# Gates in groups of 32, a gated sum on two more engines, and the entry of a state space layer as five stages behind the tiles

## The chip, the cores and the metric

One core of a Trainium2 chip runs the whole kernel as one program. The metric is device time in microseconds (us), the median of three runs. A profile of one more execution gives every instruction's start and duration on each engine: TensorE (PE; its weight loads are PEld), VectorE (DVE), ScalarE (ACT), GpSimd (POOL) and SyncE (SP). A name with q (SPq, ACTq, POOLq) is the engine's own sequence of DMA issues and waits.

## The reference

Eight images of 128 channels and 64 x 64 points give 32768 nodes of 128 values. The model has two layers. In each, a convolution is followed by a graph attention over 524288 edges, whose result picks, for each node, two of four experts:

```
agg    = sum over incoming edges of alpha * h[src]          # 16 values a node
scores = layernorm(agg) averaged over 4 heads               # 4 values a node
w      = softmax of the two largest scores, 0 for the others
x      = x + sum_e w[e] * expert_e(norm(x))                 # the gated sum
```

The second layer's convolution is a state space model (Mamba-2). Its entry is, for each node, with n1 and n2 normalisations over the 128 channels:

```
xs = n2(n1(x)) * ln_w + ln_b
dt = softplus(W_dt . xs + dt_bias)        # 32 rows
```

Both xs and dt go to memory; the scan over them, an exit and the second attention follow.

## The kernel before

The program runs its stages one after the other, each a block in which every engine has its own list of instructions, ended by a barrier. Three of the stages matter here.

The second block of `attention` (from L1196) runs once in each layer: gates, then the gated sum. GpSimd fetches one row of totals for each of 256 blocks of 128 nodes by indirect DMA (L1295). VectorE first prepares what edges carry over from one partition to the next (to L1421). Then `group(q)` (L1428) computes the gates `gt` of 64 blocks (`GROUP`, L922) in 59 VectorE instructions, with four turns of ScalarE (`act_turn`, a full handover each time). A tile is 512 nodes, four blocks; there are 64 tiles and 16 to a group. SyncE loads a tile's four expert outputs (`yin`, 1 MB) and x (`xin`) into one of three buffers (`AHEAD`); the load of tile t+3 waits until tile t is copied out (`added`). `blend(t)` on VectorE (L1484) multiplies each block's four expert outputs by their gates and adds them up: 16 instructions. TensorE adds x (a product of 512 columns with the identity) and the four transposed blocks (L1314, L1317) in one of two banks `mixP`. `leave(t)` on ScalarE copies the sum out (L1336) and SyncE stores it. `tiles` writes the order: group 0 first, then tile by tile, with the next group ahead of tile 4 of each group's 16.

`mamba_in` (L1502) is a program of its own behind it. SyncE loads x again, 64 tiles of 512 nodes. Each tile passes five stages that `lagged` (L155) keeps one step apart, in the order 3, 1, 2, 0, 4 on each engine: n1 mean and centring, n1 variance and scaling, n2 mean and centring, n2 variance and scaling (with the affine step), and the step sizes. In one step TensorE does five products of 512 columns (L127 and L131 twice each, L1556), ScalarE two squares (L140), two roots of two instructions each (L145, L147) and four instructions of the softplus (L1569 to L1575), VectorE two centrings (L136), two scalings (L151), the affine step (L1590) and the softening (L1594). All that TensorE needs in a step was made in the step before. GpSimd issues the stores of xs and dt and waits for each to land.

Of the kernel before, what the change touches and what calls it, by code (L numbers as in the profile page):

```python
# [30 lines left out]
class Flag:  # L31


    def __init__(self, sem): self.sem=sem
# [64 lines left out]
class Norm:  # L99


    def __init__(self, nc, room, name, mean_w, eps, source, arrived, dest, dest_free):
# [7 lines left out]
        self.mean=room.pb(name+"_mean",[P,T])  # L110
        self.var=room.pb(name+"_var",[P,T])
# [16 lines left out]
    def pe_var(self,pe,i,par):  # L128
        self.squared.of(pe,i)
        self.logged.before(pe,i,1)  # L130
        self.nc.tensor.matmul(self.var[:,:],self.mean_w,self.sq[:,par,:],start=True,stop=True).then_inc(self.spread.sem,1)  # L131
# [790 lines left out]
GROUP=64  # L922
# [102 lines left out]
def attention(nc, keep, src, dst, ad, table, rows_d, state_d, bgat, gamma, beta, eye, x, xn, w1, b1, w2, b2, ffn, x_out, beside=None, tag="g"):  # L1025
# [4 lines left out]
    with ExitStack() as ctx0:  # L1030
# [165 lines left out]
        with ExitStack() as ctx:  # L1196
# [7 lines left out]
            row=r.sb("row",[NF,10,P])  # L1204
# [30 lines left out]
            rowsP=r.pb("rowsP",[NF,4,P])  # L1235
            topsP=r.pb("topsP",[NF,P])
            colP=r.pb("colP",[P,2,32])
            movedP=[r.pb(f"movedP{k}",[P,2,HI]) for k in range(2)]
# [3 lines left out]
            part=r.sb("part",[P,2,BLOCKS,P])  # L1242
            xo=r.sb("xo",[P,2,T])
# [4 lines left out]
            blended,mixed,added=r.sem("blended"),r.sem("mixed"),r.sem("added")  # L1248
# [48 lines left out]
            def _(pe):  # L1297
# [4 lines left out]
                nc.tensor.matmul(topsP[:,:],tops[:,:],ident[:,:],start=True,stop=True).then_inc(pe_done,1)  # L1302
# [8 lines left out]
                for t in range(TILES):  # L1311
# [977 lines left out]
```

## Time and profile before

| what | value |
|---|---|
| median of 3 runs | 17989.77 us (17969.37 to 17993.69) |
| profiled execution | 17981.01 us, span 17979.5 us |
| VectorE busy in the span | 7920.9 us (44%) |
| ScalarE busy | 4027.1 us (22%) |
| GpSimd busy | 9760.8 us (54%) |
| gates and tiles, layer 0 | 7809.2 to 8362.4 us |
| entry of the state space layer | 8362.4 to 8903.4 us |
| gates and tiles, layer 1 | 17417.3 to the end |

Most of the span goes to the sorting and gathering of edges, which the change leaves alone. A share of the span says little about the three stages above: they are read one by one, by their own windows and timelines. In a timeline row, "x12" merges twelve instructions, and the brackets give the engine's idle time before the row and what ended it. The matrix products are of f32; the profile shows each as two records.

### The profile page before, as it was taken

The numbers are of one execution on the slowest core, as the hardware profiler recorded it, in microseconds if no ns is written. First come the engines' busy times: TensorE is split into PE (matmuls) and PEld (weight loads), VectorE is DVE, ScalarE is ACT, GpSimd is POOL, SyncE is SP. The second block draws the span as 40 slices with busy tenths as digits, with TensorE's granted clock in tenths as the row PEclk, the third lists the DMA queues.
The fourth block names the chain that finished last, engine by engine and source line by source line (L and its number), as shares of the span: only waits on it lengthen the run. The fifth ranks groups of instructions, "written<-read, shape, count | busy, mean of one in ns | idle before, by whom it ended". The sixth has DMA issues, their size and how long they took to land. (4 is left out here: it accounts for less than half of the span.)

```text
span 17979.5 us, 237539 instructions
## 1 busy us (share of the span) xinstructions
PE 7273.0 (40%) x86506; PEld 3911.3 (22%) x86506; DVE 7920.9 (44%) x12617; ACT 4027.1 (22%) x6749; POOL 9760.8 (54%) x10003
## 2 busy tenths in 40 slices
PE   0179701422112221125799999873222112221114
PEld 0123301211111111012255555331111011111112
DVE  9978589511111111147588888641111111111128
ACT  0123201211000111003665656551111001111000
POOL 0012588777777777771110101147777777777764
PEclk9589855666556666567899999986666566665556
DMA  1011211422222222235211111343222222222226
GB/s 47 0 51 43 78 37 15 104 65 61 57 54 58 61 61 59 53 102 181 69 49 47 49 47 49 122 132 70 61 61 61 54 58 57 61 61 57 54 57 220
DMA packets 949418, 1207.43 MB, mean 67 GB/s; under 512 B 371956, under 2 KB 587092, under 8 KB 929236
## 3 DMA queue, kind: packets, MB, share of 16 engines
q1 hardware_dynamic: 394036, 571.90, 9.8%
q10 hardware_dynamic: 225888, 444.68, 7.3%
q0 software_dynamic: 328768, 179.97, 7.3%
q8 instruction: 602, 9.86, 0.2%
q14 instruction: 124, 1.02, 0.0%
HBM read 672.45 MB, written 523.25 MB: 67 GB/s over the span
## 5 line engine op out<-in xcount | busy, mean ns | idle before, releaser
L963 POOL DMA_INDIRECT g_got<-table,g_ring x8192 | 8040.0, 981 | 2518.7 <-issue 2489.1
L1160 DVE TENSOR_TENSOR g_z<-g_gs,g_adm 128x512 f32<-128x512 f32 x64 | 44.0, 688 | 6003.3 <-DMA g_gs<-rows 6003.3
L1004 PE MATMUL g_ffn<-g_xn,g_w 128*128 128x512 f32 x1024 | 559.8, 691 | 3962.7 <-ACT g_hid L1018 3936.6
L1004 PE MATMUL g0s_turn<-g_xn,g_w 128*128 128x512 f32 x1024 | 557.3, 688 | 3309.5 <-ACT g0s_ei L1018 3308.3
L1116 ACT ACTIVATE g_low<-g_z 128x512 f32<-128x512 f32 x64 | 38.5, 601 | 6722.5 <-DVE g_z L1160 6710.6
L529 POOL DMA_INDIRECT m2b_got<-dst,k_blki x256 | 243.6, 951 | 2174.7 <-DVE m2b_le L541 2114.1
L1004 PEld LDWEIGHTS g_ffn<-g_xn,g_w 128*128 128x128 f32 x1024 | 191.9, 216 | 4284.5 <-ACT g_hid L1018 4189.7
L1004 PEld LDWEIGHTS g0s_turn<-g_xn,g_w 128*128 128x128 f32 x1024 | 190.4, 215 | 3630.2 <-ACT g0s_ei L1018 3561.0
L1295 POOL DMA_INDIRECT g_tot<-state,k_last_row x512 | 579.0, 1131 | 156.1 <-issue 156.1
L529 POOL DMA_INDIRECT cb_got<-dst,k_blki x256 | 251.0, 981 | 725.0 <-DVE cb_le L541 661.9
L909 POOL DMA_INDIRECT ad<-h_hs,k_start_row x512 | 502.7, 982 | 240.6 <-issue 150.6
L1023 DVE TENSOR_TENSOR g_y<-g_ffn,g_b 128x512 f32<-128x512 f32 x256 | 177.1, 692 | 988.6 <-PE g_ffn L1010 957.6
L1023 DVE TENSOR_TENSOR g_y<-g0s_turn,g_b 128x512 f32<-128x512 f32 x256 | 177.0, 692 | 953.3 <-PE g0s_turn L1010 924.4
L1181 DVE TENSOR_TENSOR_SCAN g_out<-g_low,g_out 128x128 f32<-128x128 f32 x1280 | 559.2, 529 | 2.2
L683 PE MATMUL c_eP<-c_kern,c_pick 128*128 128x512 f32 x1152 | 550.1, 606 | 10.6 <-DVE c_prod L771 3.1
L520 POOL IOTA cb_pid_i<- 128x128 int32 x1 | 0.2, 234 | 960.4 <-POOLq L466 960.4
L1782 PE MATMUL m_sg<-m_R,m_after 128*128 128x512 f32 x1024 | 511.1, 622 | 0.2 <-issue 0.2
L1010 PE MATMUL g0s_turn<-g_w,g0s_ei 128*128 128x128 f32 x4096 | 474.1, 277 | 54.0 <-ACT g0s_ei L1018 54.0
L1010 PE MATMUL g_ffn<-g_w,g_hid 128*128 128x128 f32 x4096 | 474.1, 277 | 54.0 <-ACT g_hid L1018 54.0
L1010 PEld LDWEIGHTS g0s_turn<-g_w,g0s_ei 128*128 128x128 f32 x4096 | 462.2, 192 | 106.7 <-issue 93.9
L1010 PEld LDWEIGHTS g_ffn<-g_w,g_hid 128*128 128x128 f32 x4096 | 462.1, 192 | 106.8 <-issue 93.9
L296 DVE TENSOR_TENSOR s_keys<-s_keys 128x1024 f32<-128x1024 f32 (+1 forms) x354 | 461.7, 1304 | 13.2 <-ACT s_keys L447 6.4
(437 smaller groups left out, 18327.7 us busy)
## 6 DMA issues: line engine op xcount, KB each, us to landing
g_got<-table,g_ring POOLq DMA_INDIRECT x8192
ffn<-g_y ACTq DMA_DIRECT2D x128, 1024.0 KB, 4.8
g_yin<-ffn SPq DMA_DIRECT2D x128, 1024.0 KB, 7.5
rows<-g_got SPq DMA_DIRECT2D x512, 192.0 KB, 1.9
g_gs<-rows ACTq DMA_DIRECT2D x64, 1536.0 KB, 6.3
state<-g_out ACTq DMA_DIRECT2D x64, 1536.0 KB, 5.4
h_x<-x SPq DMA_DIRECT2D x128, 256.0 KB
xn<-h_xn ACTq DMA_DIRECT2D x128, 256.0 KB
```

What stands on the lines that cost most here:

```text
L296: V.tensor_tensor(low_to,low(a),high(a),ALU.max if falls else ALU.min).then_inc(cmpd,1)
L529: pool.indirect_dma_start(self.got[:,par,k,:],None,self.dst_dram,bass.IndirectOffsetOnAxis(ap=self.keep.blki[:,c:c+1],axis=0)).then_inc(se ...
L683: nc.tensor.matmul(eP[k%3][:,:],picks[:,k,:],kern[:,par,:],start=True,stop=True).then_inc(spreadk,1)
L909: pool.indirect_dma_start(ad,bass.IndirectOffsetOnAxis(ap=keep.start_row[:,k:k+1],axis=0),hs[:,i%2,q,20:24],None).then_inc(sent[i%2],16)
L963: pool.indirect_dma_start(self.got[:,par,k,:],None,self.table,bass.IndirectOffsetOnAxis(ap=self.ring[:,par,k:k+1].bitcast(u32),axis=0)).th ...
L1004: TE.matmul(self.hP[:,f,:],self.w1[:,e,f*P:f*P+P],self.xs[:,par,:],start=True,stop=True).then_inc(self.up,1)
L1010: last=TE.matmul(self.oP[:,q%2,e*P:e*P+P],self.hid[:,e,f,q*P:q*P+P],self.w2[:,e,f,:],start=(f==0),stop=(f==1),skip_group_check=True)
L1023: self.nc.vector.tensor_tensor(self.y[:,par,q,:],self.oP[:,q%2,:],self.b2[:,:],ALU.add).then_inc(self.biased,1)
L1160: V.tensor_tensor(z[:,:,:],gs[:,par,:,16:20],adm[:,:,:],ALU.add).then_inc(shaped.sem,1)
L1181: ins=V.tensor_tensor_scan(out[:,par,1:C+1,f],low[:,:,h],out[:,par,1:C+1,f],0.0 if begin else out[:,1-par,C,f:f+1],ALU.mult,ALU.add)
L1295: pool.indirect_dma_start(tot[:,k,:],None,state_d,bass.IndirectOffsetOnAxis(ap=keep.last_row[:,k:k+1],axis=0)).then_inc(fetched[i],16)
L1782: TE.matmul(sg[c%2][:,:],after[:,:],R[:,c*16:c*16+16,:],start=True,stop=True).then_inc(segs.sem,1)
```

## The change

Groups: `GROUP` becomes 32, so there are eight groups of eight tiles; the next group comes ahead of tile 2 of each eight.

Gated sum: ScalarE multiplies experts 0 and 1 by their gates (`gate(t)`, eight copies of 128 columns into `pair`); VectorE does experts 2 and 3 (eight instructions); TensorE adds two pair blocks and the VectorE block for each of the four blocks of a tile. ScalarE's order is now `gate(t)`, `leave(t-1)`. Both layers have this.

Entry: in layer 0 the class `Entry` puts the five stages of `mamba_in` behind each tile on the same engines: after its work on tile t, each engine does, in the order 3, 1, 2, 0, 4, stage j of tile t-2-j, over 64 + 7 steps, all written out. x is read from `xo`, where `leave` put it; the loads, the second program and its barrier are gone. SyncE stores xs and dt of tile t-5 behind the load of tile t+3. The first and second means, variances and the step sizes use the five banks that the preparation used; the logarithm shares its tile with the square.

```diff
-        self.log=room.sb(name+"_log",[P,2,T])
+        self.log=self.sq
...
-GROUP=64
+GROUP=32
...
+class Entry:
...
+    ORDER=[3,1,2,0,4]
...
+    def step(self,t,stages):
+
+        for j in self.ORDER:
+            i=t-2-j
+            if 0<=i<TILES: stages[j](i,i%2)
...
+        sp.wait_ge(self.const,1)
+        for b in range(B): sp.dma_start(self.xs_out[:,b*PADT:b*PADT+2],self.zero[:,:]).then_inc(self.pads,16)
+    def store(self,sp,i):
+        if i<0: return
+        self.affine.of(sp,i)
+        at=i//TPI*PADT+i%TPI*T+2
+        sp.dma_start(self.xs_out[:,at:at+T],self.xs[:,i%2,:]).then_inc(self.xs_put[i%2],16)
+        self.softened.of(sp,i)
+        sp.dma_start(self.dt_out[:,i*T:(i+1)*T],self.dt[:,i%2,:]).then_inc(self.dt_put[i%2],16)
...
+    def tensor(self,pe):
+        n1,n2=self.n1,self.n2
+        def step_sizes(i,par):
+            self.affine.of(pe,i)
+            self.lined.before(pe,i,1)
+            self.nc.tensor.matmul(self.dP,self.wd[:,:],self.xs[:,par,:],start=True,stop=True).then_inc(self.stepped.sem,1)
+        return [lambda i,p:n1.pe_mean(pe,i,p),lambda i,p:n1.pe_var(pe,i,p),lambda i,p:n2.pe_mean(pe,i,p),lambda i,p:n2.pe_var(pe,i,p),step_sizes]
...
+    def scalar(self,act):
+        n1,n2,A=self.n1,self.n2,self.nc.scalar
+        def softplus(i,par):
+            self.stepped.of(act,i)
+            self.softened.before(act,i,2)
+            A.activation(self.lin[:,par,:],self.dP,ACT.Identity,bias=self.db[:,0:1]).then_inc(self.lined.sem,1)
+            self.lined.of(act,i)
+            A.activation(self.soft[:,par,:],self.lin[:,par,:],ACT.Abs).then_inc(self.sized.sem,1)
+            self.sized.of(act,i)
+            A.activation(self.soft[:,par,:],self.soft[:,par,:],ACT.Exp,scale=-1.0).then_inc(self.decayed.sem,1)
+            self.decayed.of(act,i)
+            A.activation(self.soft[:,par,:],self.soft[:,par,:],ACT.Ln,bias=1.0).then_inc(self.logged.sem,1)
+        return [lambda i,p:n1.act_square(act,i,p),lambda i,p:n1.act_root(act,i,p),lambda i,p:n2.act_square(act,i,p),lambda i,p:n2.act_root(act,i,p),softplus]
...
+    def vector(self,dve):
+        n1,n2,V=self.n1,self.n2,self.nc.vector
+        def scale(i,par):
+            n2.dve_scale(dve,i,par)
+            n2.normed.of(dve,i)
+            V.tensor_scalar(self.xs[:,par,:],self.xs[:,par,:],self.lw[:,0:1],self.lb[:,0:1],ALU.mult,ALU.add).then_inc(self.affine.sem,1)
+        def soften(i,par):
+            self.logged.of(dve,i)
+            if i>=2: dve.wait_ge(self.dt_put[par],i//2*16)
+            V.scalar_tensor_tensor(self.dt[:,par,:],self.lin[:,par,:],0.0,self.soft[:,par,:],ALU.max,ALU.add).then_inc(self.softened.sem,1)
+        return [lambda i,p:n1.dve_centre(dve,i,p),lambda i,p:n1.dve_scale(dve,i,p),lambda i,p:n2.dve_centre(dve,i,p),scale,soften]
...
+            bank=[r.pb(f"bank{k}",[P,T]) for k in range(5)]
...
             GT=GROUP//BLOCKS
-            def tiles(body, group):
+            AFTER=7
+            def tiles(body, group, more=0):
 
                 group(0)
-                for t in range(TILES):
+                for t in range(TILES+more):
                     if t%GT==GT//4 and t//GT+1<HI//GROUP: group(t//GT+1)
                     body(t)
+            m=Entry(nc,r,bank,moving[:,:,:,:].rearrange("p a b c -> p a (b c)"),rows10[:,0:8,:].rearrange("p (a b) c -> p a (b c)",a=2),xo,added,entry) if entry else None
...
             @block.sync
@@ -1274,15 +1389,21 @@
                 def load(t):
                     k=t%AHEAD
                     if t>=AHEAD:
-                        sp.wait_ge(blended,(t-AHEAD+1)*BLOCKS*EX)
+                        sp.wait_ge(gated,(t-AHEAD+1)*BLOCKS)
+                        sp.wait_ge(blended,(t-AHEAD+1)*BLOCKS*2)
                         sp.wait_ge(mixed,t-AHEAD+1)
                     sp.dma_start(yin[:,k,:,:],ffn[t*T:(t+1)*T,:].rearrange("(q p) f -> p q f",p=P)).then_inc(y_in[k],16)
                     sp.dma_start(xin[:,k,:],x[:,t*T:(t+1)*T]).then_inc(x_in[k],16)
                 for t in range(AHEAD): load(t)
+                if m: m.sync(sp)
                 for t in range(TILES):
                     sp.wait_ge(added,t+1)
                     sp.dma_start(x_out[:,t*T:(t+1)*T],xo[:,t%2,:]).then_inc(x_put[t%2],16)
                     if t+AHEAD<TILES: load(t+AHEAD)
+                    if m: m.store(sp,t-5)
+                if m:
+                    for t in range(TILES-5,TILES): m.store(sp,t)
+                    m.stored(sp)
...
-                for t in range(TILES):
+                if m: m.tensor_start(pe)
+                def mix(t):
                     if t>=2: pe.wait_ge(added,t-1)
                     pe.wait_ge(x_in[t%AHEAD],(t//AHEAD+1)*16)
                     nc.tensor.matmul(mixP[t%2][:,:],ident[:,:],xin[:,t%AHEAD,:],start=True,stop=False,skip_group_check=True)
                     for q in range(BLOCKS):
-                        pe.wait_ge(blended,(t+1)*BLOCKS*EX-(BLOCKS-1-q))
+                        pe.wait_ge(gated,t*BLOCKS+q+1)
+                        for e in range(2): nc.tensor.matmul(mixP[t%2][:,q*P:q*P+P],pair[:,t%2,q,e,:],ident[:,:],start=False,stop=False,skip_group_check=True)
+                        pe.wait_ge(blended,(t*2+1)*BLOCKS+q+1)
                         last=nc.tensor.matmul(mixP[t%2][:,q*P:q*P+P],part[:,t%2,q,:],ident[:,:],start=False,stop=True,skip_group_check=True)
                     last.then_inc(mixed,1)
+                for t in range(TILES+AFTER):
+                    if t<TILES: mix(t)
+                    if m: m.step(t,m.tensor(pe))
...
+                def gate(t):
+                    act.wait_ge(g_ready,t//GT+1)
+                    act.wait_ge(y_in[t%AHEAD],(t//AHEAD+1)*16)
+                    if t>=2: act.wait_ge(mixed,t-1)
+                    for q in range(BLOCKS):
+                        j=t*BLOCKS+q
+                        for e in range(2):
+                            last=nc.scalar.activation(pair[:,t%2,q,e,:],yin[:,t%AHEAD,q,e*P:e*P+P],ACT.Copy,scale=gt[:,e,j:j+1])
+                        last.then_inc(gated,1)
                 def leave(t):
                     act.wait_ge(mixed,t+1)
                     if t>=2: act.wait_ge(x_put[t%2],t//2*16)
+                    if m: m.n1.centred.before(act,t,2)
                     nc.scalar.copy(xo[:,t%2,:],mixP[t%2][:,:]).then_inc(added,1)
-                tiles(leave,group)
+                def tile(t):
+                    if t<TILES: gate(t)
+                    if 0<t<=TILES: leave(t-1)
+                    if m: m.step(t,m.scalar(act))
+                if m: m.scalar_start(act)
+                tiles(tile,group,AFTER)
...
+                    dve.sem_inc(g_ready,1)
                 def blend(t):
                     dve.wait_ge(y_in[t%AHEAD],(t//AHEAD+1)*16)
                     if t>=2: dve.wait_ge(mixed,t-1)
-                    for e in range(EX):
+                    for e in range(2,EX):
                         for q in range(BLOCKS):
                             j=t*BLOCKS+q
                             one_=yin[:,t%AHEAD,q,e*P:e*P+P]
                             to=part[:,t%2,q,:]
-                            if e==0: ins=V.tensor_scalar(to,one_,gt[:,e,j:j+1],None,ALU.mult)
+                            if e==2: ins=V.tensor_scalar(to,one_,gt[:,e,j:j+1],None,ALU.mult)
                             else:
-                                dve.wait_ge(blended,(t*EX+e-1)*BLOCKS+q+1)
+                                dve.wait_ge(blended,t*2*BLOCKS+q+1)
                                 ins=V.scalar_tensor_tensor(to,one_,gt[:,e,j:j+1],to,ALU.mult,ALU.add)
                             ins.then_inc(blended,1)
-                tiles(blend,group)
-
-
-PADT=TOK+2
-NDT=32
-def mamba_in(nc, x, lnw, lnb, wdt, dtb, ones, xs_out, dt_out, tag="m1"):
...
-            def load(i,par):
-                n1.centred.before(sp,i,2)
-                sp.dma_start(xt[:,par,:],x[:,bass.ds(i*T,T)]).then_inc(x_in[par],16)
-            paired(sp,TILES,load)
...
-        def _(pool):
-            xs_stores.start(pool)
-            dt_stores.start(pool)
-            with pool.Fori(0,B) as b:
-                with pool.Fori(0,TPI//2) as t:
-                    for par in range(2):
-                        i=b*TPI+t*2+par
-                        affine.of(pool,i)
-                        pool.dma_start(xs_out[:,bass.ds(b*PADT+(t*2+par)*T+2,T)],xs[:,par,:]).then_inc(xs_stores.sems[par],16)
-                        softened.of(pool,i)
-                        pool.dma_start(dt_out[:,bass.ds(i*T,T)],dt[:,par,:]).then_inc(dt_stores.sems[par],16)
-                        xs_stores.landed(pool,i,par)
-                        dt_stores.landed(pool,i,par)
+                def tile(t):
+                    if t<TILES: blend(t)
+                    if m: m.step(t,m.vector(dve))
+                if m: m.vector_start(dve)
+                tiles(tile,group,AFTER)
...
-    def attend(l,x,x_out,beside=None):
+    def attend(l,x,x_out,beside=None,entry=None):
...
-        attend(0,x1,x2,lambda room: Ordering(nc,room,a["edges1"],src[1],dst[1],keep[1]))
-        mamba_in(nc,x2,a["lnw"],a["lnb"],a["wdt"],a["dtb"],a["c_ones"],xs,dt)
+        attend(0,x1,x2,lambda room: Ordering(nc,room,a["edges1"],src[1],dst[1],keep[1]),
+               (a["lnw"],a["lnb"],a["wdt"],a["dtb"],a["c_ones"],xs,dt))
```

## Rows read from the trace of the kernel before

**Rows 1.** Windows, a stretch each: engines' busy us, granted clock, DMA share, GB/s
```profile
core 0: us, PE busy (x) PEld busy (x) DVE busy (x) ACT busy (x) POOL busy (x), PEclk, DMA share, GB/s
7809.20:8362.40 553.20, 216.65 (x682) 120.37 (x682) 420.81 (x1339) 46.58 (x82) 284.62 (x257) 0.65 0.56 188
8362.40:8903.40 541.00, 360.44 (x640) 121.80 (x640) 238.10 (x387) 389.06 (x641) 68.25 (x128) 0.84 0.24 70
17417.30:17979.50 562.20, 218.68 (x682) 120.63 (x682) 421.01 (x1339) 46.60 (x82) 295.03 (x257) 0.65 0.55 185
17847.00:17979.00 132.00, 86.11 (x278) 49.20 (x278) 112.14 (x449) 16.39 (x28) 0.00 (x0) 0.73 0.86 304
```

**Rows 2.** Timeline, head of layer 0's gate stage: start us, us, engine, line, operation
```profile
7809.89 0.94 POOL L1295 DMA_INDIRECT g_tot<-state,k_last_row  x1 [0.36 <-issue]
...
7847.72 0.29 DVE L1421 TENSOR_SCALAR g_hasbrk<-k_hasf 128x256 f32<-128x256 f32 x1
...
7888.77 0.94 POOL L1295 DMA_INDIRECT g_tot<-state,k_last_row  x1 [0.30 <-issue]
...
7891.28 0.44 DVE L1431 TENSOR_TENSOR g_m<-g_tot,g_hasbrk 128x256 f32<-128x256 f32 x1 [43.27 <-DMA g_tot<-state,k_last_row]
```

**Rows 3.** Timeline, VectorE, one group of gates in layer 1, first to last
```profile
17810.37 0.42 DVE L1431 TENSOR_TENSOR g_m<-g_tot,g_hasbrk 128x256 f32<-128x256 f32 x1
...
17813.34 1.23 DVE L1437 TENSOR_TENSOR g_big<-g_tot,g_x 128x1024 f32<-128x1024 f32 x1 [0.96 <-ACT g_x L1326]
...
17838.10 0.23 DVE L1472 TENSOR_TENSOR g_cmp<-g_sc 128x64 f32<-128x64 f32 x1
...
17846.78 0.43 DVE L1483 TENSOR_TENSOR g_g<-g_ex,g_cmp 128x256 f32<-128x256 f32 x1
```

**Rows 4.** Timeline: one tile on VectorE (layer 1), two sums on TensorE (layer 0)
```profile
17847.24 0.87 DVE L1492 TENSOR_SCALAR g_part<-g_yin,g_g 128x128 f32<-128x128 f32 x4
17848.03 3.23 DVE L1495 SCALAR_TENSOR_TENSOR g_part<-g_yin,g_g,g_part 128x128 f32<-128x128 f32 x12
...
8331.39 2.08 PE L1317 MATMUL g_mixP<-g_eye,g_part 128*128 128x128 f32 x8 [0.54 <-DVE g_part L1495]
...
8335.38 1.28 PE L1317 MATMUL g_mixP<-g_eye,g_part 128*128 128x128 f32 x8 [0.21 <-DVE g_part L1495]
```

**Rows 5.** DMA issues of the page: KB each, median us to landing
```profile
g_yin<-ffn SPq DMA_DIRECT2D x128, 1024.0 KB, 7.5
```

**Rows 6.** Timeline, one step of the entry: TensorE, ScalarE, VectorE
```profile
8606.44 1.98 PE L131 MATMUL m_n_var<-m_n_sq,m_mw 128*128 128x512 f32 x4 [3.03 <-ACT m_n_sq L140]
...
8606.82 0.66 ACT L1569 ACTIVATE m_lin<-m_dP,m_db 32x512 f32<-32x512 f32 x1
...
8608.83 0.63 ACT L1575 ACTIVATE m_soft<-m_soft 32x512 f32<-32x512 f32 x1
8609.37 0.66 ACT L145 ACTIVATE m_n_log<-m_n_var,m_eps 128x512 f32<-128x512 f32 x1
...
8613.60 1.23 ACT L140 ACTIVATE m_n_sq<-m_n_cen 128x512 f32<-128x512 f32 x2 [1.67 <-DVE m_n_cen L136]
8614.73 0.66 ACT L1569 ACTIVATE m_lin<-m_dP,m_db 32x512 f32<-32x512 f32 x1
...
8609.58 0.68 DVE L1594 SCALAR_TENSOR_TENSOR m_dt<-m_lin,m_soft 32x512 f32<-32x512 f32 x1 [3.34 <-ACT m_soft L1575]
8611.09 0.69 DVE L151 TENSOR_TENSOR m_xs<-m_n_cen,m_n_rstd 128x512 f32<-128x512 f32 x1 [0.83 <-POOLq L64]
```

**Rows 7.** Groups of instructions by form, ScalarE: busy us, mean ns
```profile
L1326 ACT ACTIVATE g_one<-g_one,g_eps 128x64 f32<-128x64 f32 x8 | 2.8, 348 | 141.8 <-DVEq L1349 141.8
```

**Rows 8.** Timeline, TensorE, one burst of small products of the experts
```profile
15999.79 5.08 PE L1010 MATMUL g_ffn<-g_w,g_hid 128*128 128x128 f32 x44
```

**Rows 9.** Timeline, from layer 0's last tile to the entry's first product
```profile
8358.15 0.59 ACT L1336 COPY g_xo<-g_mixP 128x512 f32<-128x512 f32 x1 [3.35 <-PE g_mixP L1317]
...
8376.83 2.04 PE L127 MATMUL m_n_mean<-m_x,m_mw 128*128 128x512 f32 x2 [18.71 <-DMA m_x<-x]
```

More of the change, by code:

```diff
@@ L99, with __init__ @@
 class Norm:
-    def __init__(self, nc, room, name, mean_w, eps, source, arrived, dest, dest_free):
+    def __init__(self, nc, room, name, mean_w, eps, source, arrived, dest, dest_free, var=None, var_free=None, mean=None):
         self.nc,self.eps,self.mean_w=nc,eps,mean_w
@@ L1023, in vector, with __init__, free, sync @@
             self.nc.vector.tensor_tensor(self.y[:,par,q,:],self.oP[:,q%2,:],self.b2[:,:],ALU.add).then_inc(self.biased,1)
-def attention(nc, keep, src, dst, ad, table, rows_d, state_d, bgat, gamma, beta, eye, x, xn, w1, b1, w2, b2, ffn, x_out, beside=None, tag="g"):
+PADT=TOK+2
+NDT=32
+class Entry:
+    ORDER=[3,1,2,0,4]
+    def __init__(self, nc, r, bank, x1, lin, x, added, given):
+        self.nc=nc
+        self.lnw,self.lnb,self.wdt,self.dtb,self.ones,self.xs_out,self.dt_out=given
+        self.x1=x1
+        self.xs=r.sb("xs",[P,2,T])
+        self.mw=r.sb("mw",[P,P])
+        self.wd=r.sb("wd",[P,NDT])
+        self.lw=r.sb("lw",[P,1])
+        self.lb=r.sb("lb",[P,1])
+        self.db=r.sb("db",[NDT,1])
+        self.eps=r.sb("eps2",[P,2])
+        self.zero=r.sb("zero",[P,2])
+        self.lin=lin
+        self.soft=r.sb("soft",[NDT,2,T])
+        self.dt=r.sb("dt",[NDT,2,T])
+        self.dP=bank[4][0:NDT,:]
+        self.w_in,self.const,self.pads=r.sem("w_in"),r.sem("const"),r.sem("pads")
+        self.xs_put,self.dt_put=r.pair("xs_put"),r.pair("dt_put")
+        self.affine,self.stepped,self.lined,self.sized,self.decayed,self.logged,self.softened=r.flags("affine stepped lined sized decayed logged softened")
+        self.n1=Norm(nc,r,"n1",self.mw[:,:],self.eps[:,0:1],lambda i,par:x[:,par,:],lambda e,i,par: e.wait_ge(added,i+1),lambda i,par:x1[:,par,:],
+                     lambda e,i,par: self.n2.centred.before(e,i,2),bank[1][:,:],None,bank[0][:,:])
+        def free(e,i,par):
+            if i>=2: e.wait_ge(self.xs_put[par],i//2*16)
+            self.stepped.before(e,i,2)
+        self.n2=Norm(nc,r,"n2",self.mw[:,:],self.eps[:,1:2],lambda i,par:self.x1[:,par,:],lambda e,i,par: self.n1.normed.of(e,i),lambda i,par:self.xs[:,par,:],
+                     free,bank[3][:,:],None,bank[2][:,:])
+    def step(self,t,stages):
+        for j in self.ORDER:
+            i=t-2-j
+            if 0<=i<TILES: stages[j](i,i%2)
+    def sync(self,sp):
+        for d,s in ((self.mw[:,:],self.ones),(self.wd[:,:],self.wdt),(self.lw[:,:],self.lnw),(self.lb[:,:],self.lnb),(self.db[:,:],self.dtb)):
+            sp.dma_start(d,s).then_inc(self.w_in,16)
+        sp.wait_ge(self.const,1)
[7 more added lines that the diff above has]
+        sp.dma_start(self.dt_out[:,i*T:(i+1)*T],self.dt[:,i%2,:]).then_inc(self.dt_put[i%2],16)
+    def stored(self,sp):
+        sp.wait_ge(self.pads,16*B)
+        for s in self.xs_put+self.dt_put: sp.wait_ge(s,TILES//2*16)
+    def tensor_start(self,pe):
+        self.n1.pe_start(pe)
+        self.n2.pe_start(pe)
+        self.stepped.start(pe)
+        pe.wait_ge(self.w_in,80)
+    def tensor(self,pe):
[5 more added lines that the diff above has]
+        return [lambda i,p:n1.pe_mean(pe,i,p),lambda i,p:n1.pe_var(pe,i,p),lambda i,p:n2.pe_mean(pe,i,p),lambda i,p:n2.pe_var(pe,i,p),step_sizes]
+    def scalar_start(self,act):
+        self.n1.act_start(act)
+        self.n2.act_start(act)
+        for f in (self.lined,self.sized,self.decayed,self.logged): f.start(act)
+        act.wait_ge(self.const,1)
+        act.wait_ge(self.w_in,80)
+    def scalar(self,act):
[11 more added lines that the diff above has]
+        return [lambda i,p:n1.act_square(act,i,p),lambda i,p:n1.act_root(act,i,p),lambda i,p:n2.act_square(act,i,p),lambda i,p:n2.act_root(act,i,p),softplus]
+    def vector_start(self,dve):
+        V=self.nc.vector
+        self.n1.dve_start(dve)
+        self.n2.dve_start(dve)
+        self.affine.start(dve)
+        self.softened.start(dve)
+        V.memset(self.eps[:,0:1],1e-6)
+        V.memset(self.eps[:,1:2],1e-5)
+        V.memset(self.zero[:,:],0.0).then_inc(self.const,1)
+        dve.wait_ge(self.w_in,80)
+    def vector(self,dve):
[9 more added lines that the diff above has]
+        return [lambda i,p:n1.dve_centre(dve,i,p),lambda i,p:n1.dve_scale(dve,i,p),lambda i,p:n2.dve_centre(dve,i,p),scale,soften]
@@ L1030, in attention @@
+def attention(nc, keep, src, dst, ad, table, rows_d, state_d, bgat, gamma, beta, eye, x, xn, w1, b1, w2, b2, ffn, x_out, beside=None, entry=None, tag="g"):
     with ExitStack() as ctx0:
@@ L1234, in attention @@
             gt=r.sb("g",[P,4,HI])
[L1235 to L1238, printed above, removed]
+            bank=[r.pb(f"bank{k}",[P,T]) for k in range(5)]
+            rowsP=bank[0][0:NF,:].rearrange("p (a b) -> p a b",b=P)
+            topsP=bank[1][0:NF,0:P]
+            colP=bank[2][:,0:64].rearrange("p (a b) -> p a b",b=32)
+            movedP=[bank[3+k][:,:].rearrange("p (a b) -> p a b",b=HI) for k in range(2)]
             AHEAD=3
@@ L1247, in attention @@
             x_put=r.pair("x_put")
-            blended,mixed,added=r.sem("blended"),r.sem("mixed"),r.sem("added")
+            gated,blended,mixed,added=r.sem("gated"),r.sem("blended"),r.sem("mixed"),r.sem("added")
+            g_ready=r.sem("g_ready")
             p_in=r.sem("p_in")
```

103 lines of the change are left out of this document (9 added, 94 removed).

## The prediction

> **What bounds the kernel now.** I read the stage windows first [rows 1]. The change lies in three of them: the gates and tiles of layer 0 (553.2 us), the entry of the state space layer (541.0 us, to 8903.4), and the gates and tiles of layer 1 (562.2 us, to the end). In none is an engine full: VectorE has 421 of 553 us, ScalarE 389 of 541 us. So waits set these stages, and I read each one's timeline.
>
> At the head of a gate stage the first group of 64 blocks waits for its fetches [rows 2]: GpSimd issues one every 1.25 us, the sixty-fourth at 7888.77, and VectorE, done with its preparation at 7848.0, starts at 7891.28, 82.1 us into the stage. One group of gates then takes VectorE 36.9 us [rows 3]. The tiles: VectorE needs 4.1 us for one (4 products at 0.22, 12 at 0.27) [rows 4], but 28 of them in a row took 132 us, 4.7 each [rows 1]: a load takes 7.5 us to land [rows 5] and only three are on the way.
>
> In the entry the reader follows one tile step [rows 6]. It repeats every 7.91 us (8606.82 to 8614.73) and ScalarE's own order sets it: four root instructions from 8609.37, a wait of 1.67 us until VectorE has scaled and centred, two squares, then the softplus. TensorE's five products of the next step start at 8606.44, beside the softplus. That cover is what the change touches.
>
> **The change, part by part.** *Groups of 32.* Thirty-two fetches less on the head: group 0 starts 40.0 us earlier, at 42.2 us. A group's 59 VectorE instructions keep their fixed part: 256 columns take 0.42, 1024 take 1.23, 64 take 0.23 us [rows 3], so about 0.16 each plus 1.04 ns a column, and about 0.03 between. With 59 x 0.18 and 1.4 for ScalarE's four turns, 12 us stay and 24.9 halve: 24.4 us by this, 24.2 added up by operation; I take 24.2. Eight are 194 us against 148. Group 1 still needs sixty-four fetches, for which I allow 3 us more beside VectorE's work: it starts at 85 us in both layers (66.4 after group 0, two tiles, a wait) and ends at 109. Later fetches (32 x 1.25 = 40 us) hide behind the 60 us and more that eight tiles and a group take; without that cover they would cost what is missing of 40.
>
> *The gated sum.* Two of four experts go to ScalarE as eight copies of 128 columns with a scale. None stands in the trace: 64 columns with a pointer take 0.348 [rows 7], 512 take 0.66 [rows 6], so 128 about 0.39, less 0.09 of overlap (0.63 long, next after 0.54 [rows 6]): 0.31 each, 2.5 us a tile; bounds 0.25 and 0.40. VectorE falls to 0.87 + 1.07 = 1.95 us. TensorE gets 12 small products instead of 4: 0.22 us each in a long burst at the full level (44 records, two to a product, in 5.08 us [rows 8]), 0.49 at the low one (8 records in 2.08 us, the last some 0.38 long [rows 4]).
>
> The Trainium skill's "ScalarE: Activation LUTs", section Rules for kernel authors, sends a multiply to VectorE, not ScalarE. The trace agrees on price (0.31 against 0.22 [rows 4, 6, 7]), and that page's pointer figures, one per copy, would make 0.29 of it, 2.4 us a tile by estimate.
>
> *Layer 1.* ScalarE now copies tile t out only behind the gating of tile t+1, and the load of t+3 hangs on that copy. After a group (time 0): copy of t-1 at 1.8, copy of t at 6.6 (its sum is ready then). From there loads run in two chains, each copy + 0.5 for the store's issue + 6.5 to 7 to land + 2.5 gating + 0.6 copy, 10.5 per two tiles. So tile t+2 is gated from 8.8, t+4 from 19, t+6 from 29.3, t+7 from 35.2; VectorE begins the next group at 37.2 and ends it at 61.6 with ScalarE's first turn. Two tiles, group 1 to 109, six cycles of 61.6 to 479, six last tiles and their copy 30, store and end 3.4 (8358.15 + 0.59 to 8362.4 [rows 1, 9]): 512 us against 562, **50 us gained**. Bounds: landings of 8 make cycles of 65 and gain 26; tiles at the 4.1 us that VectorE needed alone gain 92.
>
> *Layer 0: the entry's five stages behind each tile.* The order on each queue decides. VectorE blends tile t+1 behind the softening of the step before, which waits for ScalarE's last softplus instruction; TensorE sums t+1 ahead of its step's products. What ran beside the softplus now runs after it. From its end E: softening holds VectorE to E + 0.65; four products at 0.22 and the first of the second round: the first block is whole at E + 1.8 (ScalarE's pair of it at E + 0.7). Block 0 and nine more products at 0.22: 4.05. The first variance product, about 1.06 [rows 6]: 5.2. Root to next softplus, 8609.37 to 8614.73, is 5.36 [rows 6]; about 0.3 of it was VectorE waiting for GpSimd's store queue (8611.09), which is gone: 10.3. Softplus 2.64 (8606.82 to 8608.83 + 0.63): a period of **12.9 us**. At the low level the sum ends at 6.7, the variance takes 2.04 (8376.83 [rows 9]): **16.5**. ScalarE's gating (to E + 2.4) and copy (to 3.0) hide in its wait for the variance, at 5.2; uncovered they would cost their 3.0. The other four products, 0.9 each, hide behind ScalarE's roots and squares. I take the middle, 14.7: tiles ran at a mean granted clock of 0.73, the stage of the entry at 0.84 [rows 1]; the levels are 2.4 and 1.2 GHz, and the sum follows on a stretch in which TensorE waits some 4 us. Always full and always low through the sum are the bounds.
>
> The sum from 7809.2: 109 to the end of group 1; steps 2 to 5, an estimate of some 7 to 12 each as the stages join, 39; 58 full periods 853; groups 2 to 7, which nothing covers, 6 x 24.2 = 145; seven draining steps, at most 7.7 each, 36; stores and exit 4: 1186 us. Before: 553.2 + 541.0 = 1094.2. **92 us lost**, though the start of the second program (8358.74 to the first product at 8376.83 [rows 9]) is saved in it.
>
> *At nothing.* The 64 loads of x fall away. Stores of xs and dt go from GpSimd's to SyncE's queue: behind their waits (scaled, then softened, a period later) stand the next store of x and the next load, which still gets over a period of lead, 14 us or more, against 7.5 to land; uncovered, up to 7.5 a tile. New waits (the copy on the first centring, xs on its store, ScalarE on the gates) are met a period earlier or by the same group. GpSimd has only fetches. Shared log and bank tiles add no instruction.
>
> **Sum:** +92 - 50 = +42 on the profiled 17981.0 us (span 17979.5): **18023 us**, 0.23% more. The median of the runs shown, 17989.8, lies 8.8 above the profiled one.
>
> **The rivals.** *A, forecast: the period lies near the middle.* 14.0 to 15.4 makes 17982 to 18064. Chance 0.46.
>
> *B, the clock stays up: faster.* Place: the twelve products ahead of each variance. If TensorE runs them at the full level, the period is 12.9 and 58 x 1.8 = 104 us fall away: 17919. Below a period of 14.0 the kernel begins to gain, below 13.35 by over 0.2%. For it: the entry's granted clock of 0.84, with 67% busy [rows 1]. Against it: the longer wait before every sum. Chance 0.22.
>
> *C, the sum always at the low level.* 58 x 1.8 more: 18127. For it: 0.73 in the tiles, and the entry's first product of 512 columns, after a wait, ran at the low level [rows 9]. The Trainium skill's "TensorE: Matmul & The Clock Gate", section Loop structure matters more than you think, says that the loop nest decides whether matmuls stay warm, and that waits between bursts lose it; by it this order of queues is the bad one, and the mean clocks [rows 1] agree that bursts with waits are not all at the full level. Chance 0.18.
>
> *D, layer 1's loads are not the limit.* With 92 us gained there and 14.7 in layer 0: 17981, no change. For it: VectorE and ScalarE need 2 to 3.1 us a tile; against it the copy behind the gating in the program's order. Chance 0.14.
>
> **How the numbers follow.** 0.2%, 36 us, is about what a measurement of this kernel can tell from no change. Faster by more: nearly all of B and a little of A and D: 0.23. Within: the lower half of A and most of D: 0.30. Slower: the upper half of A and all of C: 0.47. The range reaches to B and C, which hold their periods' bounds, with some of layer 1's: 17905 to 18130; A alone, with layer 1's bounds, 17950 to 18080.
>
> **What would show it.** The last softplus instruction, one tile to the next, 14.7 us apart outside groups, and ScalarE waiting for the variance product, about 2 to 4 us in each; a stage of 1186 us from 7809 and the next at about 8995; VectorE's share there about a half. In layer 1, 61 us from one group's first instruction to the next, ScalarE's gating waiting for loads, a stage of 512 us. Twelve-product bursts at 2.7 us say B, at 5.9 us C. Wrong would be: periods near 11, where ScalarE's own work alone would set them (7.91 - 1.67 + 3.1 = 9.3 us of instructions, and that wait), groups of 30 us or more, or a stage in which SyncE's loads come late.

## The result and the profile after

The changed kernel takes 18032.5 us against 17986.5 us of the kernel before (medians of 8 runs each on one chip): ratio 1.0024, 95% interval 1.0014 to 1.0034, slower by 46 us. The forecast was 18023 us, 42 us more.

The stage windows (columns as in [rows 1]), layer 0 from its gates to the start of the state space layer's core, then layer 1:

```profile
core 0: us, PE busy (x) PEld busy (x) DVE busy (x) ACT busy (x) POOL busy (x), PEclk, DMA share, GB/s
7808.30:8978.60 1170.30, 692.30 (x2346) 412.28 (x2346) 558.25 (x1446) 589.14 (x1250) 251.45 (x257) 0.79 0.35 107
17486.40:18041.20 554.80, 290.78 (x1706) 233.58 (x1706) 322.13 (x1059) 198.80 (x610) 254.85 (x257) 0.78 0.59 188
```

Layer 0 took 553.2 + 541.0 us and takes 1170: 76 more. Layer 1 took 562.2 and takes 554.8: 7 less. Between the two the stages that the change leaves alone took 6 us less, and layer 0 began 0.9 us earlier: 62 us more in this one span, against 46 in the medians.

The timeline of one step of layer 0, which answers to [rows 6] and, for the sum, to [rows 4]:

```profile
8401.40 0.63 ACT L1110 ACTIVATE g_soft<-g_soft 32x512 f32<-32x512 f32 x1
8401.93 2.43 ACT L1467 ACTIVATE g_pair<-g_yin,g_g 128x128 f32<-128x128 f32 x8
8402.06 0.68 DVE L1131 SCALAR_TENSOR_TENSOR g_dt<-g_row,g_soft 32x512 f32<-32x512 f32 x1 [3.25 <-ACT g_soft L1110]
...
8402.66 0.97 PE L1439 MATMUL g_mixP<-g_eye,g_pair 128*128 128x128 f32 x4 [3.79 <-ACT g_pair L1467]
...
8403.84 0.79 PE L1441 MATMUL g_mixP<-g_eye,g_part 128*128 128x128 f32 x2 [0.21 <-DVE g_part L1638]
...
8404.42 1.06 PE L1439 MATMUL g_mixP<-g_eye,g_pair 128*128 128x128 f32 x4
...
8406.70 0.61 PE L1439 MATMUL g_mixP<-g_eye,g_pair 128*128 128x128 f32 x4
...
8407.37 1.88 PE L133 MATMUL g_bank<-g_n_sq,g_mw 128*128 128x512 f32 x4
8408.43 0.69 ACT L147 ACTIVATE g_n_sq<-g_bank,g_eps 128x512 f32<-128x512 f32 x1 [3.61 <-PE g_bank L133]
...
8412.38 1.23 ACT L142 ACTIVATE g_n_sq<-g_n_cen 128x512 f32<-128x512 f32 x2 [1.36 <-DVE g_n_cen L138]
...
8415.53 0.63 ACT L1110 ACTIVATE g_soft<-g_soft 32x512 f32<-32x512 f32 x1
```

The softplus's last instruction comes 14.1 us after the one before here (13.9 to 15.4 us over the stage, outside groups). Behind it stand softening and blending on VectorE, then the sum on TensorE, and only then the first variance; ScalarE waits 3.61 us for it. The windows of three stretches of the same step show the sum's clock:

```profile
8402.20:8403.80 1.60, 0.97 (x4) 0.67 (x4) 1.60 (x7) 1.60 (x7) 0.00 (x0) 0.74 0.13 31
8403.80:8407.50 3.70, 3.66 (x21) 3.67 (x22) 0.77 (x3) 1.03 (x3) 0.00 (x0) 0.65 0.48 102
8407.50:8409.50 2.00, 2.00 (x6) 0.83 (x5) 0.00 (x0) 1.03 (x2) 0.00 (x0) 1.00 0.94 316
```

TensorE came from a wait of 3.8 us; the sum was granted 0.65. Its early blocks ran at the low level (the second: 1.06 us for two products) and its last at the full one (0.61 us), and behind it all is at the full one.

In layer 1 a group (VectorE's timeline, first and last instruction; [rows 3]) and the tiles behind it (timeline of ScalarE and of the loads; [rows 5, 9]):

```profile
17694.10 0.29 DVE L1573 TENSOR_TENSOR g_m<-g_tot,g_hasbrk 128x128 f32<-128x128 f32 x1
...
17717.09 2.43 ACT L1467 ACTIVATE g_pair<-g_yin,g_g 128x128 f32<-128x128 f32 x8
...
17718.41 0.29 DVE L1625 TENSOR_TENSOR g_g<-g_ex,g_cmp 128x128 f32<-128x128 f32 x1
...
17719.89 2.44 ACT L1467 ACTIVATE g_pair<-g_yin,g_g 128x128 f32<-128x128 f32 x8
17720.02 0.34 SPq L1401 DMA_DIRECT2D out_x<-g_xo  x1
...
17720.47 0.38 SPq L1395 DMA_DIRECT2D g_yin<-ffn  x1
...
17726.34 1.02 DVE L1635 TENSOR_SCALAR g_part<-g_yin,g_g 128x128 f32<-128x128 f32 x4 [3.62 <-DMA g_yin<-ffn]
```

A group takes 24.6 us. Two of the tiles that are loaded by then follow 2.8 us apart; most of the others wait for loads, VectorE 172 us in 48 of the 64 tiles.

### The profile page after: what moved, and what is told of

The parts are those of the page before. It is cut to its first block and busy times, and to the rows that moved or that the text cites. A ratio compares the mean times of both kernels' runs of the same rounds, so it can differ in the third digit from the quotient of the medians.

```text
span 18041.2 us, 240694 instructions
## 1 busy us (share of the span) xinstructions
PE 7445.7 (41%) x88554; PEld 4187.9 (23%) x88554; DVE 7722.6 (43%) x12057; ACT 4334.7 (24%) x7804; POOL 9619.4 (53%) x9875
## 5 line engine op out<-in xcount | busy, mean ns | idle before, releaser
L1439 PE MATMUL g_mixP<-g_eye,g_pair 128*128 128x128 f32 x2048 | 416.0, 339 | 605.1 <-ACT g_pair L1467 605.1
L1416 POOL DMA_INDIRECT g_tot<-state,k_last_row x512 | 505.6, 988 | 156.2 <-issue 156.2
L685 PE MATMUL c_eP<-c_kern,c_pick 128*128 128x512 f32 x1152 | 550.0, 606 | 10.6 <-DVE c_prod L773 3.1
L1439 PEld LDWEIGHTS g_mixP<-g_eye,g_pair 128*128 128x128 f32 x2048 | 369.3, 251 | 694.1 <-ACT g_pair L1467 670.3
```

The costliest lines, as they stand in the source:

```text
L685: nc.tensor.matmul(eP[k%3][:,:],picks[:,k,:],kern[:,par,:],start=True,stop=True).then_inc(spreadk,1)
L1416: pool.indirect_dma_start(tot[:,k,:],None,state_d,bass.IndirectOffsetOnAxis(ap=keep.last_row[:,k:k+1],axis=0)).then_inc(fetched[i],16)
L1439: for e in range(2): nc.tensor.matmul(mixP[t%2][:,q*P:q*P+P],pair[:,t%2,q,e,:],ident[:,:],start=False,stop=False,skip_group_check=True)
```

## The experiments

"Layer 0" is the stretch from its gates to the state space layer's core (1170 us in the changed kernel, 1094 before), "layer 1" the last stage (555, 562). The kernel before ran beside each set on the same chip, and "faster than before" is against it. A total also holds the stages that an edit leaves alone. The longest behind layer 0, the state space layer's core, does the same instructions in every kernel and took 2425 to 2483 us in their profiled executions (one kernel, further down, lies outside). So a difference of some tens of us is read from the stage that was edited, not from the total.

**Entry apart.** `Entry` is not passed; the old `mamba_in` follows.

> The changed kernel with the state space layer's entry back in a program of its own; groups of 32 and the split gated sum stay. Theory O (order): layer 0's 75 us are lost because the entry's steps stand behind the tiles on every queue. Then layer 0's gates and tiles take about what layer 1's take after the change (555 us), the entry 541 us as before, together 1096 instead of 1169 us: about 17960 us (17940 to 17985), a little faster than the kernel before. Rival G (the split sum or the small groups themselves cost layer 0 the time): the gate stage takes some 628 us and the kernel stays near 18030 us.

17934 us, ratio 0.9988 (0.9979 to 0.9998), 20 us faster than before. Layer 0's gates took 553.5 us, the entry 539.3: the whole loss of layer 0 lies in the merging, and the split sum and small groups together cost that layer's gates nothing and gave nothing (553.2 before). Theory O holds, rival G falls.

**Entry apart, groups of 64.**

```diff
-GROUP=32
+GROUP=64
```

> The same with groups of 64 blocks again (entry apart, split sum kept), so that only the split sum is left of the change in each layer's gates. By the rows of before and after a layer's groups cost 4 x 36.9 = 148 us instead of 8 x 24.2 = 194, and the head is 40 us longer: alone about 6 us less a layer. Theory L (loads set the tiles): three tiles are loaded during each group and then go at 2.5 to 3 us instead of 5.3; four groups fewer lose this, some 28 us a layer, so this run is 20 to 45 us above the one with groups of 32. Rival: loads are not the limit, tiles cost the same anywhere, and it is 0 to 15 us below it.

18010 us, 1.0024 (1.0015 to 1.0034): 76 us above the run with groups of 32, more than expected. The gates took 585.9 and 583.3 us, 63 more in the two layers. So groups of 32 win some 32 us a layer, and the split sum alone loses 21 to 33 against the kernel before. Theory L's sign holds, its size (20 to 45) does not.

**Copy first in layer 1.**

```diff
+                    if not m and 0<t<=TILES: leave(t-1)
                     if t<TILES: gate(t)
-                    if 0<t<=TILES: leave(t-1)
+                    if m and 0<t<=TILES: leave(t-1)
```

> The changed kernel, with ScalarE in layer 1 copying tile t-1 out before it gates tile t (layer 0 unchanged). Theory L (layer 1's tiles wait for loads, and a load is issued only behind a copy that stands behind the gating of the next tile): loads go out 2.4 us and more earlier, a tile takes 4.2 to 4.7 us instead of 5.3, layer 1's stage falls from 555 to some 505 to 530 us, the kernel to about 17995 us (17975 to 18010). Rival (the transfers themselves are as fast as they get, or an engine sets the tiles): stage 555 us, kernel 18032 us.

17980 us, 1.0013 (1.0003 to 1.0023); layer 1 532.3 us. The copy behind the gating cost 22 us: theory L in its sign, with a gain just short of what it expected (a stage of 505 to 530 us).

**TensorE's sum last in layer 0.**

```diff
-                    if t<TILES: mix(t)
                     if m: m.step(t,m.tensor(pe))
+                    if t<TILES: mix(t)
```

> The changed kernel with one swap on TensorE's queue: it does the entry's five products of a step ahead of the sum of the tile, so that the sum runs beside ScalarE's softplus and the next gating. Theory O (order): ScalarE's first root starts about 3 us after the softplus instead of 6.4, the period in layer 0 falls from 14.0 to between 10.6 (sum at the full clock) and 12.2 us (low clock): 58 x 3.4 = 197 to 58 x 1.8 = 104 us less, 17835 to 17928 us, likeliest 17860. Rival S (ScalarE's own instructions with their waits on VectorE set the period): no change, 18030 us. Rival C (the low clock of the sum sets it wherever it stands): at most the 104 us, 17930 us.

17747 us, 0.9886 (0.9868 to 0.9904), 208 us faster than before; layer 0 918.5 us. Timeline of one period, ScalarE's gating to the next:

```profile
8384.26 2.43 ACT L1467 ACTIVATE g_pair<-g_yin,g_g 128x128 f32<-128x128 f32 x8
...
8386.60 0.56 ACT L1473 COPY g_xo<-g_mixP 128x512 f32<-128x512 f32 x1
...
8386.83 0.61 PE L1439 MATMUL g_mixP<-g_eye,g_pair 128*128 128x128 f32 x4
...
8387.06 0.67 ACT L147 ACTIVATE g_n_sq<-g_bank,g_eps 128x512 f32<-128x512 f32 x1
...
8390.99 1.23 ACT L142 ACTIVATE g_n_sq<-g_n_cen 128x512 f32<-128x512 f32 x2 [1.35 <-DVE g_n_cen L138]
...
8394.67 2.43 ACT L1467 ACTIVATE g_pair<-g_yin,g_g 128x128 f32<-128x128 f32 x8
```

10.41 us, even below the 10.6 expected with the sum at the full clock: nothing stands between copy and root any more, and the sum runs at 0.61. One swap takes 252 us off layer 0, three times what the merging lost. Theory O holds; rivals S and C fall.

**Gating in the wait for the centring.** TensorE as above; ScalarE in layer 0:

```diff
+                    if m: m.step(t,m.scalar(act),[3,1])
                     if t<TILES: gate(t)
+                    if m: m.step(t,m.scalar(act),[2,0,4])
                     if 0<t<=TILES: leave(t-1)
-                    if m: m.step(t,m.scalar(act))
```

> The changed kernel with TensorE's sum behind the entry's products, as in e4_sum_last, and in layer 0 another order on ScalarE too: roots, gating, squares, softplus, copy. In e4_sum_last a period was 10.4 us, in which ScalarE waited 1.35 us for VectorE's centring and worked the rest. Theory O (order alone sets the period, and this wait is the last that an order can hide): the gating fills it, the period is 9.1 to 9.4 us, layer 0 falls by another 58 x 1.1 = 64 us to about 855 us, and the kernel is some 270 us (250 to 290) faster than the kernel before. Rival W (the later gating makes the sum late, and the copy and the next variance wait for it): the period stays at 10.4 us or grows, 208 us or less.

18009 us, 1.0017 (1.0008 to 1.0027), layer 0 1155 us: theory O failed, and rival W's number came true without its cause. The sum ended at 8410.8 and neither the copy nor the variance waited for it. The timeline shows a wait that I had not thought of:

```profile
8405.42 0.57 SPq L1396 DMA_DIRECT2D g_xin<-x  x1
...
8406.03 0.43 SPq L1075 DMA_DIRECT2D xs<-g_xs  x1
...
8412.75 0.69 DVE L153 TENSOR_TENSOR g_xs<-g_n_cen,g_n_rstd 128x512 f32<-128x512 f32 x1 [6.16 <-issue]
```

The copy came late and SyncE waits for it. The store of xs, which stands behind it on that queue, was issued only 6.7 us before VectorE could write the buffer again; VectorE stood idle for 6.16 us of them. The profile names no releaser ("issue"), so that the store was the cause is a reading, which the next run tests.

**The store of xs earlier.** The same, with

```diff
+                    if m: m.store_xs(sp,t-4)
                     if t+AHEAD<TILES: load(t+AHEAD)
-                    if m: m.store(sp,t-5)
+                    if m: m.store_dt(sp,t-5)
...
```

> e5_gate_in_the_wait, in which VectorE waited some 6 us in every period for the store of the state space layer's input two tiles before (issued on SyncE's queue only behind x's copy, which that order had made late; 6.5 us to land); here that store is issued for a tile one step younger and ahead of the next load. Theory O with this store as the step that failed in e5_gate_in_the_wait: VectorE's wait goes, a period is 9.1 to 9.6 us, layer 0 some 850 to 880 us instead of 1155, the kernel 250 to 290 us faster than the kernel before. Rival W (the late gating itself makes the sum and the variance late): the period stays above 10.4 us, the kernel at most 208 us faster than the kernel before.

17700 us, 0.9828 (0.9813 to 0.9843), 307 us faster; layer 0 834.6 us. Timeline and window of one period:

```profile
8405.80 0.56 ACT L1478 COPY g_xo<-g_mixP 128x512 f32<-128x512 f32 x1
...
8408.75 2.43 ACT L1472 ACTIVATE g_pair<-g_yin,g_g 128x128 f32<-128x128 f32 x8
...
8411.09 1.13 ACT L142 ACTIVATE g_n_sq<-g_n_cen 128x512 f32<-128x512 f32 x2
...
8414.68 0.56 ACT L1478 COPY g_xo<-g_mixP 128x512 f32<-128x512 f32 x1
...
8406.30:8415.20 8.90, 8.87 (x38) 4.63 (x36) 5.48 (x15) 8.74 (x21) 0.00 (x0) 1.00 0.66 214
```

8.88 us a tile; ScalarE and TensorE are busy 8.7 and 8.9 of 8.9 us, at a granted clock of 1.00. VectorE's wait is gone and the period is below 10.4 us, so the store was the cause in the run before, and rival W falls. The gain in layer 0, 260 us against the kernel before, is more than theory O had expected (a stage of 850 to 880 us).

**Six buffers in layer 1.**

```diff
-            AHEAD=3
+            AHEAD=3 if entry else 6
```

> The changed kernel with six buffers for loads in layer 1 in place of three (layer 0 unchanged). In layer 1's tiles between groups the transfers run at 340 to 390 GB/s (1.5 MB a tile, so some 4.3 us each), and during a group at next to nothing, since three buffers are full. Theory R (rate and idle time of the transfers: what is lost is their pause in each group of 24 us): loads go on through the groups, up to five tiles are there after each, a cycle of eight tiles and a group falls from 58.7 to 40 to 48 us, layer 1's stage from 555 to some 440 to 500 us, the kernel to 10 to 70 us below the kernel before. Theory L (only the order of copy and gating holds the loads back): a few us, as far as ScalarE waits less; the kernel stays 30 to 43 us above the kernel before.

17953 us, 0.9988 (0.9978 to 0.9997), layer 1 481.4 us: theory R; theory L's few us fall. The DMA view of layer 1 in 40 slices (busy tenths and GB/s), first the changed kernel, then this one:

```profile
DMA  8100140099915995198916993188706982389883
GB/s 268 36 10 9 10 124 9 10 300 300 302 46 148 335 295 169 33 315 293 297 21 189 287 332 133 36 302 307 265 0 220 312 299 80 120 288 300 293 285 136
```

```profile
DMA  6930004006993399808992599429970799059982
GB/s 226 369 91 10 9 10 141 8 11 213 359 393 123 81 316 388 300 11 264 379 386 58 169 358 391 170 54 322 397 293 0 260 385 396 8 176 369 364 315 89
```

Both pause in groups. Between the pauses a slice reaches 397 GB/s with six buffers and 335 with three, and more tiles are there after each group: a cycle of group and tiles is 52.2 us (mean of six) instead of 61.4. That is a smaller gain than the 40 to 48 us expected. (The 58.7 us in the expectation is a mean that counts the short first cycle too.)

**Sum last, copy first and six buffers; and all together.**

> e4_sum_last in layer 0, and in layer 1 e3_copy_first and e6_six_ahead together. If the two stages add up: layer 0's 252 us and layer 1's 73 us of e6_six_ahead, and a few us for the earlier copy, which counts for less where six loads are out: some 280 us (260 to 300) faster than the kernel before, layer 1's stage 460 to 482 us. If copy and buffers are two separate gains in layer 1 (22 and 73 us), its stage is about 460 us; if they are the same one, 480.

> e9_early_store in layer 0 with layer 1 of e10_sum_last_six. If e9_early_store does what theory O says: some 340 us (310 to 365) faster than the kernel before; if rival W holds, no better than e10_sum_last_six.

17750 us, 0.9861 (0.9845 to 0.9876), and 17671 us, 0.9818 (0.9804 to 0.9831): 257 and 337 us faster than before, the first just short of what was expected. Layer 1 took 515 us in both, outside the 460 to 482 expected and 33 more than with six buffers alone: the two gains of layer 1 do not add up, and with six buffers the early copy costs. Timeline of two tiles (the first of these kernels), and of two with six buffers alone:

```profile
17530.80 0.59 ACT L1473 COPY g_xo<-g_mixP 128x512 f32<-128x512 f32 x1 [1.28 <-PE g_mixP L1441]
...
17531.28 2.45 ACT L1467 ACTIVATE g_pair<-g_yin,g_g 128x128 f32<-128x128 f32 x8
...
17535.01 0.59 ACT L1473 COPY g_xo<-g_mixP 128x512 f32<-128x512 f32 x1 [1.28 <-PE g_mixP L1441]
```

```profile
17726.31 0.59 ACT L1473 COPY g_xo<-g_mixP 128x512 f32<-128x512 f32 x1 [0.61 <-PE g_mixP L1441]
...
17729.85 0.59 ACT L1473 COPY g_xo<-g_mixP 128x512 f32<-128x512 f32 x1 [0.61 <-PE g_mixP L1441]
```

With loads at hand, gating, end of the sum and copy form one chain of 4.2 us, in which ScalarE stands 1.28 us; with the gating ahead of the copy a tile takes 3.5 us and ScalarE stands 0.61. By the sum of stages, all together with the copy behind the gating would be some 33 us less still, an estimate; it was not run.

**TensorE's wait filled.** Eight products on constants ahead of the sum, and the same with four:

```diff
...
+                    if m and t>=7:
+                        for k in range(8): nc.tensor.matmul(fill[:,:],ident[:,:],ident[:,:],start=True,stop=True)
```

> The changed kernel; in layer 0 TensorE does eight products of 128 columns on constants, into a bank that nobody reads, between the product of x and the wait for the first gated block, so that it is busy where it waited. Theory C (part of the period of 14.0 us is the low clock of the sum after the wait): the sum's first blocks run at the full level, the period falls to 12.9 to 13.4 us, 58 x 0.6 to 1.1 = 35 to 64 us less, the kernel at 20 us below to 10 us above the kernel before. Rival (the clock stays low in them too, and they make the sum late): 58 x up to 2 us more, 43 to 160 us above the kernel before.

> e7_filled_wait with four products on constants in place of eight. There layer 0 fell by 29 us, and the stage behind it, the state space layer's core, in which TensorE is busy 97% of the time, took 2557 us at a granted clock of 0.94 instead of 2473 at 0.97, though its instructions are the same. Theory H (the work added in layer 0 is paid for in the clock of the stage behind): about half of it, the core 2500 to 2530 us, the kernel 70 to 110 us above the kernel before. Rival (the core's clock has nothing to do with the products added, another cause of that one kernel): the core at 2455 to 2490 us, layer 0 at 1150 to 1165, the kernel 0 to 45 us above the kernel before.

18099 us, 1.0066 (1.0050 to 1.0083), and 18041 us, 1.0023 (1.0012 to 1.0034). With eight, layer 0 fell by 29 us, to 1141.3, a little less than the 35 to 64 of theory C. Outside groups the periods are of two kinds: 16 of 51 are 12.93 us long, the others 14.0 to 14.5. Timeline of one of the 16:

```profile
7992.88 0.63 ACT L1110 ACTIVATE g_soft<-g_soft 32x512 f32<-32x512 f32 x1
...
7995.65 0.61 PE L1442 MATMUL g_mixP<-g_eye,g_pair 128*128 128x128 f32 x4
...
8005.81 0.63 ACT L1110 ACTIVATE g_soft<-g_soft 32x512 f32<-32x512 f32 x1
```

Here the whole sum runs at the full level (granted 1.00), and the variance product starts 3.5 us behind the sum's first block, as in all 16. In the others it starts 4.6 to 5.1 us behind it, since early blocks are still at the low level (granted 0.65 in a period of 14.3 us). The eight products shortened TensorE's wait from 3.8 to 2.0 us and did not remove it. So they lifted the clock of the sum in some periods only, and those show what a period takes in this order with the sum at the full level.

The stage behind took 84 us more than in the changed kernel, and so the total missed theory C's range. Windows of that stage, changed kernel, eight, four:

```profile
8978.60:11451.30 2472.70, 2382.76 (x68872) 1277.04 (x68872) 2148.20 (x2849) 1459.04 (x2563) 243.46 (x258) 0.97 0.16 48
```

```profile
8962.10:11519.00 2556.90, 2451.62 (x68872) 1301.59 (x68872) 2150.39 (x2849) 1460.68 (x2563) 244.75 (x258) 0.94 0.16 47
```

```profile
8978.40:11430.70 2452.30, 2372.82 (x68872) 1275.54 (x68872) 2146.07 (x2849) 1458.96 (x2564) 243.19 (x258) 0.98 0.16 49
```

With four, layer 0 did not move (1170.4) and the core stayed within its usual 2425 to 2483 us. So theory H did not hold at half the dose, and what lowered the clock behind the eight stays open.

**Sum on VectorE again**, with `gate` and its products taken out:

```diff
...
-                for e in range(2,EX):
+                for e in range(EX):
...
```

> The changed kernel with the gated sum undone: all four experts on VectorE and four small products on TensorE again, in both layers; order, groups and entry as in the change. From the softplus's end VectorE softens to 0.65 and blends to 4.8 us, the variance follows at 5.5 to 6.0 instead of 6.2. Theory O (the order sets the period, not the split): layer 0 within 30 us of the change's 1169 us; layer 1 loses the wait of the copy behind the gating, some 20 us: 0 to 45 us above the kernel before. Rival T (the twelve products of the split sum cost the time): layer 0 falls by 58 x 2 us and more, the kernel is 70 us or more below the kernel before. Rival V (VectorE becomes the bound without the split): layer 0 grows by 58 x 2 us, 150 us above the kernel before.

18071 us, 1.0060 (1.0042 to 1.0077): layer 0 1235 us, 65 more, layer 1 533.8, 21 less. Between theories O and V: TensorE gets its blocks late and all at once. Its sum in the timeline, and the sum's window:

```profile
8412.81 2.07 PE L1438 MATMUL g_mixP<-g_eye,g_part 128*128 128x128 f32 x8 [6.68 <-DVE g_part L1634]
...
8412.80:8414.90 2.10, 2.09 (x9) 2.09 (x10) 0.74 (x3) 0.00 (x0) 0.00 (x0) 0.50 0.87 270
```

TensorE waited 6.68 us, its granted clock was 0.50, and the root follows 7.4 us behind the softplus, not 6.4. In this order the split helps layer 0 by 65 us. Layer 1's 533.8 us are about what it took with the split and the copy first (532.3), so the split's loss there seems to be that of the copy's place.

## Why the prediction was right

| step of the sum | forecast, us | measured, us |
|---|---|---|
| group 0 starts, group 1 ends (from the stage's start) | 42.2, 109 | 42.4, 108.0 |
| a group of 32 | 24.2 | 24.2 to 24.8 |
| a period of layer 0 | 14.7 (12.9 to 16.5) | 14.5 (mean of 57) |
| drain | 36 | 36.2 |
| layer 0 | 1186 | 1170 |
| a cycle in layer 1 | 61.6 | 61.4 (mean of six) |
| tiles behind layer 1's last group, copy and end | 33.4 (six tiles) | 77.2 (fourteen tiles) |
| layer 1 | 512 | 555 |

The measured period is the time from the first softplus to the last, less the drain and six groups of 24.2 us, over 57. The gating on ScalarE takes 2.43 us a tile, forecast 2.5.

**Layer 0: right in mechanism and size.** What ran beside the softplus came behind it; the swap on TensorE's queue alone took 252 us off, and with the entry apart the loss was gone. The level of the clock was the open term. The prediction took the middle of two bounds and gave the wait ahead of the sum as its reason; the trace shows that wait, 3.79 us, and a sum that starts low and ends full, granted 0.65. The lower bound can be read as well: the 16 periods with the whole sum at the full level took 12.93 us, against 12.9 forecast. So of the 4.1 us between the period here, 14.5, and that of the swap, 10.4, the low clock of the sum is some 1.6 and the place of the sum some 2.5; the swap removed both. The 29 us that the eight products won are only a part of the clock's price, since in most periods it stayed low. The Trainium skill's "TensorE: Matmul & The Clock Gate", section Loop structure matters more than you think, says that the loop nest decides whether matmuls stay warm; this case agrees for queues: the same twelve products were granted 0.65 in the changed order and 1.00 in the one of 8.88 us a tile.

**Layer 1: a wrong count.** Cycle and mechanism were right, the gain was 7 us and not 50. The step that failed is "six last tiles and their copy 30": group 7 stands ahead of tile 50, so fourteen tiles follow it (64 less two, less six times eight), some 5.3 us each. For the kernel before, the prediction had counted the tiles behind the last group rightly, 28. These 44 us were nearly all of the gain. They hid in the total, because layer 0 came out 16 us lower, the other stages 7, and the medians lie 16 below the difference of the two profiled executions. With the right count the same sum would have given some 86 us more, not 42: that the total came within 4 us of the measured one is luck.

**Rival D** was wrong for this kernel: loads were the limit of layer 1, through three buffers and the copy's place. The gain that it named was nearly there to be had: with six buffers the stage is 81 us shorter than before, against the 92 that VectorE alone allowed.

**"At nothing"** held for the stores of xs and dt in the changed kernel: VectorE's scaling waits there for ScalarE's root, not for a store. The prediction warned of the next load, should SyncE's queue run late. When moving the copy made that queue late, it was the store of xs that was uncovered, 6.2 us a tile.

## What to carry to other kernels

When two pipelines are put on the same queues, write down for each engine which work of one stands ahead of the work that the other's critical engine waits for; one swapped pair of lines was worth some 250 us of layer 0 here, five times what the whole change cost. After each swap look at the next queue, DMA issues included, since a store issued late on one engine is a wait on another. Count the work behind the last repeat of a pattern from the loop's own indices, and test gains of one stage together, as they may not add up.

## What was not expected of the hardware

The state space layer's core does the same instructions each time, with TensorE busy 96% of it, and no edit touched it. Yet it took 2425 us at a granted clock of 0.98 in the kernel with the swap, 2473 at 0.97 in the changed one, and 2557 at 0.94 behind the eight filling products. The last is 74 us above the slowest of the other kernels here, and the four executions of that kernel lie within 19 us of one another, so it is not one odd execution. With four products it was not seen. A busier TensorE in layer 0 does not explain it by itself: in the run with the early store TensorE was busy 587 of 835 us there, with eight products 756 of 1141, a smaller share, and the early store's core took 2459 us. The cause is not known.
